# Counting stage in quarters with contiguous one-hots, and less TensorE work in the graph layers

### What does this kernel compute?

```python
edge_index = jnp.stack([src, dst])
x = _layernorm(x + _L0_gnn_ref(x, W, attn, src, dst), axis=-1)             # attention, 4 heads of 64
x = _layernorm(x + _L1_gnn_ref(x, edge_index, edge_weight, ...), axis=-1)  # 3 layers
x = _layernorm(x + _L2_gnn_ref(x, src, dst, edge_weight, W, b), axis=-1)
x = _layernorm(x + _L3_gnn_ref(x, edge_attr_8, W, b, edge_index), axis=-1)

def _L1_gnn_ref(...):
    h = x @ W_in + b_in
    for l in range(3):
        msgs = edge_weight[:, None] * h[col]
        pooled = jax.ops.segment_sum(msgs, row, num_segments=3125) + h
        hid = jax.nn.relu(_bn_train(pooled @ W1[l] + b1[l], g1[l], be1[l]))
        rep = hid @ W2[l] + b2[l]
        h = jax.nn.relu(_bn_train(rep, g_out[l], b_out[l]))
    return h
```

### What does the change do?

- The loads of the edge list are split into 112 partitions and 15, and the last, partial partition is loaded by GpSimd's queue.
- The counting works in quarters of 104 columns instead of halves of 208. The high one-hots of both halves and the low ones of the second half are laid out with the numbers of one edge next to each other, by a tensor_tensor comparison with an iota row; the low ones of the first half keep their layout. The matmul's operands trade places.
- The store of the edge list is awaited only ahead of the loads that read it, two stages on.
- In the next stage the z products come ahead of the counting of uses.
- In the layers the last chunk of columns ends at node 3,125 (309 columns in place of 384), and in layers 1 and 2 VectorE adds the node's own features, which lie in xT, as it takes the sums out of PSUM.

```diff
@@ -189,10 +193,11 @@
         key_f = sb("key_f", [P, EC], F32, pre)
         high_b = sb("high_of_node", [P, EC], BF16, pre)
         low_b = sb("low_of_node", [P, EC], BF16, pre)
-        of_high = [flat(t[:, :, :]).bitcast(BF16)[:, 0:HIGH * CPH].rearrange("p (n c) -> p n c", c=CPH) for t in (big, x)]
+        of_high = [flat(t[:, :, :]).bitcast(BF16)[:, 0:HIGH * CPH].rearrange("p (c n) -> p c n", n=HIGH) for t in (big, x)]
+        iota_b = sb("iota_b", [P, LOW], BF16, pre)
         of_low = [flat(acc[:, :, :]).bitcast(BF16)[:, 0:LOW * CPH].rearrange("p (n c) -> p n c", c=CPH),
-                  sb("low_one_hots", [P, LOW, CPH], BF16, pre)]
-        by_low = sb("count_by_low", [LOW, HIGH], F32, pre)
+                  sb("low_one_hots", [P, CPH, LOW], BF16, pre)]
+        by_high = sb("count_by_high", [HIGH, LOW], F32, pre)
         counts = sb("counts", [P, NT], F32, pre)
         first_row = sb("first_row", [P, NT], F32, pre)
         tile_total = sb("tile_total", [P, NT], F32, pre)
...
@@ -237,24 +242,23 @@
             return step
 
         with ExitStack() as ps, stage(
-            "s_cleared", "s_keys", "s_edges", "s_table", "s_const", "s_pool", "s_chain", "s_dve", "s_pe", "s_rest", "s_marked",
-        ) as ((s_cleared, s_keys, s_edges, s_table, s_const, s_pool, s_chain, s_dve, s_pe, s_rest, s_marked), block):
+            "s_cleared", "s_keys", "s_last_key", "s_edges", "s_last", "s_table", "s_const", "s_pool", "s_chain", "s_dve", "s_pe", "s_rest", "s_marked",
+        ) as ((s_cleared, s_keys, s_last_key, s_edges, s_last, s_table, s_const, s_pool, s_chain, s_dve, s_pe, s_rest, s_marked), block):
             sums = ps.enter_context(nc.psum_tensor("sums", [P, 1], F32))
-            by_number = ps.enter_context(nc.psum_tensor("by_number", [LOW, HIGH], F32))
+            by_number = ps.enter_context(nc.psum_tensor("by_number", [HIGH, LOW], F32))
             by_node = ps.enter_context(nc.psum_tensor("by_node", [P, NT], F32))
             by_tile = ps.enter_context(nc.psum_tensor("by_tile", [P, 2, NT], F32))
             heads = w_sb[:, :, 0:HZ].rearrange("p k (h o) -> p k h o", h=H)
 
             def load(engine, name, to, first, landed):
 
-                left = ETAIL - first
-                whole = left // EVEN * EVEN
-                e = EFULL * EC + first
-                engine.dma_start(to[0:EFULL, :], A[name][first:e].rearrange("(p c) -> p c", c=EC)).then_inc(landed, 16)
-                engine.dma_start(to[EFULL:EFULL + 1, 0:whole].rearrange("p (a c) -> p a c", a=EVEN),
-                                 A[name][e:e + whole].rearrange("(p a c) -> p a c", p=1, a=EVEN)).then_inc(landed, 16)
-                engine.dma_start(to[EFULL:EFULL + 1, whole:left],
-                                 A[name][e + whole:E].rearrange("(p c) -> p c", p=1)).then_inc(landed, 16)
+                for p0, p1 in ((0, EVEN), (EVEN, EFULL)):
+                    engine.dma_start(to[p0:p1, :], A[name][p0 * EC + first:p1 * EC + first].rearrange("(p c) -> p c", c=EC)).then_inc(landed, 16)
+
+            def load_rest(engine, name, to, first, landed):
+
+                engine.dma_start(to[EFULL:EFULL + 1, 0:ETAIL - first],
+                                 A[name][EFULL * EC + first:E].rearrange("(p c) -> p c", p=1)).then_inc(landed, 16)
 
             @block.scalar
             def _(act):
...
@@ -289,6 +293,8 @@
 
             @block.gpsimd
             def _(pool):
+                pool.wait_ge(s_cleared, 1)
+                load_rest(pool, "dst", key_dst, 0, s_last_key)
                 nc.gpsimd.memset(a_diag[:, :, :], 0.0).then_inc(s_pool, 1)
                 nc.gpsimd.memset(xT[:, :, N:NPAD], 0.0).then_inc(s_pool, 1)
                 nc.gpsimd.memset(ident[:, :], 0.0).then_inc(s_pool, 1)
...
@@ -305,6 +311,9 @@
                                allow_small_or_imprecise_dtypes=True).then_inc(s_pool, 1)
                 nc.gpsimd.iota(home[:, :], [[P, NT]], P * EC, channel_multiplier=1,
                                allow_small_or_imprecise_dtypes=True).then_inc(s_pool, 1)
+                load_rest(pool, "src", key_src, 0, s_last)
+                load_rest(pool, "dst", key_next, 1, s_last)
+                load_rest(pool, "edge_weight", weight, 0, s_last)
                 pool.wait_ge(s_pool, 10)
                 nc.gpsimd.affine_select(out=ident[:, :], in_=ident[:, :], compare_op=ALU.not_equal, fill=1.0,
                                         base=0, pattern=[[-1, P]], channel_multiplier=1).then_inc(s_const, 1)
...
@@ -324,25 +333,40 @@
                 last(nc.vector.memset(every[:, :], 1.0))
                 last(nc.vector.memset(every_b[:, :], 1.0))
                 last(nc.vector.memset(eps[:, :], LN_EPS))
-                dve.wait_ge(s_keys, 48)
+                dve.wait_ge(s_keys, 32)
+                dve.wait_ge(s_last_key, 16)
+                dve.wait_ge(s_pool, 5)
+                last(nc.vector.tensor_copy(iota_b[:, :], iota[:, 0:LOW]))
                 last(nc.vector.tensor_copy(key_f[:, :], key_dst[:, :]))
                 last.step(nc.vector.tensor_scalar(part[:, :], key_dst[:, :], LOW.bit_length() - 1, None, ALU.logical_shift_right))
                 last(nc.vector.tensor_copy(high_b[:, :], part[:, :]))
                 last.step(nc.vector.scalar_tensor_tensor(low_b[:, :], part[:, :], -float(LOW), key_dst[:, :], ALU.mult, ALU.add))
-                for k in range(HALVES):
-                    cols = slice(k * CPH, (k + 1) * CPH)
-                    for of, number, count in ((of_high[k], high_b, HIGH), (of_low[k], low_b, LOW)):
-                        for n in range(count):
-                            ins = nc.vector.tensor_scalar(of[:, n, :], number[:, cols], float(n), None, ALU.is_equal)
-                        ins.then_inc(s_marked, 1)
-                dve.wait_ge(s_edges, 144)
+                def each(cols, count):
+                    return cols.rearrange("p (c a) -> p c a", a=1).broadcast_to([P, CPP, count])
+
+                def numbers(count):
+                    return iota_b[:, 0:count].rearrange("p (a n) -> p a n", a=1).broadcast_to([P, CPP, count])
+
+                for k in range(PARTS):
+                    cols, half = slice(k * CPP, (k + 1) * CPP), k * HALVES // PARTS
+                    mine = slice(k * CPP - half * CPH, (k + 1) * CPP - half * CPH)
+                    if half == 0:
+                        for n in range(LOW):
+                            ins = nc.vector.tensor_scalar(of_low[0][:, n, mine], low_b[:, cols], float(n), None, ALU.is_equal)
+                    else:
+                        ins = nc.vector.tensor_tensor(of_low[1][:, mine, :], each(low_b[:, cols], LOW), numbers(LOW), ALU.is_equal)
+                    ins.then_inc(s_marked, 1)
+                    nc.vector.tensor_tensor(of_high[half][:, mine, :], each(high_b[:, cols], HIGH), numbers(HIGH),
+                                            ALU.is_equal).then_inc(s_marked, 1)
+                dve.wait_ge(s_edges, 96)
+                dve.wait_ge(s_last, 48)
                 last.step(nc.vector.tensor_tensor(term[:, 0, :], key_next[:, :], key_dst[:, :], ALU.is_lt))
                 last.step(nc.vector.reduce_sum(jumps[:, :], term[:, 0, :], AX.X))
                 records(last, key_dst, key_src, rec_dst)
                 step = exchange(dve, s_dve, s_pe)
                 step()
                 last(nc.vector.tensor_copy(unordered[:, :], sums[:, 0:1]))
-                last.step(nc.vector.tensor_copy(by_low[:, :], by_number[:, :]))
+                last.step(nc.vector.tensor_copy(by_high[:, :], by_number[:, :]))
                 dve.wait_ge(s_const, 2)
                 step()
                 last.step(nc.vector.tensor_copy(counts[:, :], by_node[:, :]))
...
@@ -359,16 +383,17 @@
 
             @block.tensor
             def _(pe):
-                for k in range(HALVES):
-                    pe.wait_ge(s_marked, 2 * k + 2)
-                    for c in range(CPH):
-                        nc.tensor.matmul(by_number[:, :], of_low[k][:, :, c], of_high[k][:, :, c],
-                                         start=k + c == 0, stop=k == HALVES - 1 and c == CPH - 1)
+                for c in range(EC):
+                    if c % CPP == 0:
+                        pe.wait_ge(s_marked, 2 * (c // CPP) + 2)
+                    k, i = c // CPH, c % CPH
+                    nc.tensor.matmul(by_number[:, :], of_high[k][:, i, :], of_low[0][:, :, i] if k == 0 else of_low[1][:, i, :],
+                                     start=c == 0, stop=c == EC - 1)
                 pe.wait_ge(s_dve, 1)
                 nc.tensor.matmul(sums[:, 0:1], every[:, :], jumps[:, :], start=True, stop=True).then_inc(s_pe, 1)
                 pe.wait_ge(s_dve, 2)
                 for odd in range(2):
-                    last = nc.tensor.matmul(by_node[odd * LOW:(odd + 1) * LOW, :], ident[0:LOW, 0:LOW], by_low[:, odd::2],
+                    last = nc.tensor.matmul(by_node[odd * LOW:(odd + 1) * LOW, :], by_high[:, :], ident[0:HIGH, odd:HIGH:2],
```

(57 more changed lines are left out.)

### What did one profiled run look like?

One profiled execution on the slowest core, in us unless ns is written; L12 is line 12 of the kernel. 1 busy time (PEld: TensorE's weight loads), 2 busy tenths in 40 slices (PEclk: granted clock), 3 DMA queues, 4 the chain that ended last, 5 costly groups with the idle time before them and its releaser, 6 DMA issues. The chain is left out here.

```text
span 3528.7 us, 43546 instructions
## 1 busy us (share of the span) xinstructions
PE 2835.5 (80%) x8778; PEld 1564.7 (44%) x8778; DVE 1609.7 (46%) x5005; ACT 1009.8 (29%) x2889; POOL 1295.0 (37%) x1396
## 2 busy tenths in 40 slices
PE   5679999935676766899999989998899977677663
PEld 5454444413333334445544554454555643333331
DVE  4269999984676667000110020003321254455556
ACT  0156666615666665000210030003311140000002
POOL 0347777736777773100010000000000006777773
PEclk9989999967776667999999999999999986666766
DMA  1335555524333331533333323340333303333332
GB/s 62 91 95 160 166 167 167 163 72 130 106 106 106 106 106 49 191 130 123 108 129 126 124 96 134 123 131 3 121 123 106 121 23 101 104 105 105 104 105 83
DMA packets 283602, 394.53 MB, mean 112 GB/s; under 512 B 50641, under 2 KB 198715, under 8 KB 283067
## 3 DMA queue, kind: packets, MB, share of 16 engines
q1 hardware_dynamic: 195632, 252.35, 21.7%
q0 software_dynamic: 58176, 119.09, 12.6%
q10 hardware_dynamic: 29640, 21.33, 1.9%
HBM read 296.59 MB, written 96.02 MB: 111 GB/s over the span
## 5 line engine op out<-in xcount | busy, mean ns | idle before, releaser
L503 POOL DMA_INDIRECT gathered_sums<-node_table,src_of_use x440 | 417.9, 950 | 1274.2 <-PEq L509 1140.4
L1098 PE MATMUL dense<-adj_tiles,acc 128*128 128x512 f32 (+1 forms) x2100 | 811.2, 548 | 7.5 <-DMA adj_tiles<-adjacency 7.5
L1098 PEld LDWEIGHTS dense<-adj_tiles,acc 128*128 128x128 f32 x2100 | 399.5, 190 | 414.0 <-issue 288.5
L515 PE MATMUL total_g<-gathered_sums,select_sums 128*128 128x256 f32 x880 | 389.6, 565 | 171.6 <-DVE select_sums L523 86.6
L976 PE MATMUL adj<-pick_lo,pick_hi 128*128 128x200 f32 x1632 | 468.8, 372 | 55.0 <-ACT pick_hi L961 10.9
L1654 PE MATMUL total<-gathered,select 128*128 128x260 f32 x880 | 371.2, 545 | 166.1 <-DVE gathered L1669 79.8
L1631 POOL DMA_INDIRECT gathered<-z_table,src_of_use x440 | 419.1, 952 | 191.2 <-issue 87.8
L1005 POOL DMA_INDIRECT big<-src_scores,big x416 | 393.6, 946 | 166.3 <-issue 125.9
L1188 DVE COPY xT<-dense 128x512 f32<-128x512 f32 (+1 forms) x42 | 26.4, 628 | 857.5 <-PE dense L1104 857.5
L1615 ACT ACTIVATE gathered<-gathered,xT 128x65 f32<-128x65 f32 x1320 | 361.9, 339 | 185.8 <-DMA gathered<-z_table,src_of_use 182.3
L976 PEld LDWEIGHTS adj<-pick_lo,pick_hi 128*128 128x128 f32 x1632 | 248.1, 190 | 276.1 <-issue 254.2
(11 more groups left out here) (271 smaller groups left out, 2192.3 us busy)
## 6 DMA issues: line engine op xcount, KB each, us to landing
adj_tiles<-adjacency SPq DMA_DIRECT2D x60, 1280.0 KB
adjacency<-run SPq DMA_DIRECT2D x612, 100.0 KB
adj_tiles<-adjacency SPq DMA_DIRECT2D x45, 960.0 KB
rows_of_matrix<-adjacency SPq DMA_DIRECT2D x20, 1280.0 KB
adjacency<-run ACTq DMA_DIRECT2D x204, 100.0 KB
rows_of_matrix<-adjacency SPq DMA_DIRECT2D x15, 960.0 KB
gathered<-z_table,src_of_use POOLq DMA_INDIRECT x440, 2.8
gathered_sums<-node_table,src_of_use POOLq DMA_INDIRECT x440, 2.7
```

The source lines that it names most:

```text
L503: pool.indirect_dma_start(gathered[:, u % RING, 0:D], None, node_d, bass.IndirectOffsetOnAxis(ap=src_of_use[:, u:u + 1], axis=0)).then_inc ...
L515: nc.tensor.matmul(total[r % SUMS][:, 0:D], select[:, r, :], gathered[:, r, 0:D], start=True, stop=True).then_inc(s_sum, 1)
L1098: last = nc.tensor.matmul(sums[(j % 2) * KC + f][:, 0:n], acc[:, t, f * P:(f + 1) * P], a_buf[:, k % ABUF, t % TSET, 0:n], start=t == 0, s ...
```

### How fast was the old version?

| what | us |
|---|---|
| time, median of 3 (range) | 3528.56 (3526.67 to 3528.78) |
| profiled execution, its span | 3530.41, 3528.7 |
| first stage, until the next stage's first transpose | 0 to 115.9 |
| next stage, until the first operation of the one behind it | 115.9 to 172.7 |
| in it: GpSimd's 25 score scatters | 136.2 to 168.4 |
| in it: counting matmuls; VectorE's tail behind them | 118.4 to 132.4; 132.7 to 139.0 |
| the three layers (TensorE busy, granted clock) | 1428 to 2416 (966.9, 0.99) |
| busy over the whole span: PE, DVE, ACT, POOL | 2835.5, 1609.7, 1009.8, 1295.0 |

### What was predicted before the run?

It took TensorE's matmuls, then VectorE after the change, to bound the first stage, z products the next, TensorE the layers. Gains 37 + 3 + 10 + 43.6 = 94 us gave 3435 us, range 3412 to 3460.

### Faster or slower?

Faster: a run takes 2.8% less time than it did.

| | before | after |
|---|---|---|
| time, median (range), us | 3528.67 (3526.67 to 3531.76) | 3430.88 (3430.18 to 3433.78) |
| ratio, 95% interval | | 0.9724 (0.9707 to 0.9741) |
| span of the profiled execution, us | 3528.7 | 3428.5 |
| clock granted over the span | 0.863 | 0.861 |

What follows compares the result with a forecast made beforehand.

Steps and rivals of the forecast that it cites:

- Keys: First stage: loads split into 112 even rows and 15 others bring the keys near 9 us instead of 21.6.
- VectorE becomes the bound: First stage: VectorE's marking of one-hots needs about 47 us and sets the pace in place of TensorE's matmuls.
- TensorE keeps up: First stage: loading contiguous weights, TensorE follows VectorE's marking and ends near 67 us; gain 37 us.
- the 9 us: First stage: how far behind VectorE's end TensorE was expected to end its counting matmuls.
- Its fallback: First stage: if the matmuls stay at 161 ns, it gives only 15 us and the kernel takes 3456 us.
- First stage in all: First stage: 37 us from keys and counting, plus about 3 from the list store that isn't awaited.
- Next stage: Stage after the first: z products pace GpSimd's scatters and start 14 us sooner; counting and VectorE's 6 us tail follow; gain 10 us.
- Layers: TensorE-bound layers: 300 instructions lose 75 columns, 19 us; 200 identity instructions go, 24.6 us; 43.6 us in all.
- The clock: Layers, 988 us long: granted 0.90 in place of 0.99, they would cost 95 us more, giving 3530 us.

### Why the prediction came close, and where its steps were off

**Main cause.** Of the 100.2 us between the two profiled spans, 46.5 come from the first stage (its successor starts at 69.4 us in place of 115.9): the keys are there 14.4 us sooner, the counting then takes 54.9 us in place of 82.5, and 4.5 us go behind it. 40.8 come from the three layers, where TensorE has fewer columns and fewer instructions to pass; 8.7 come from the order of the stage behind the first. The median fell from 3528.67 to 3430.88 us, 97.8 us, where 94 were forecast.

**Keys.** The forecast was that splitting the load into 112 even partitions and 15 brings the keys near 9 us. They ended VectorE's wait at 7.2 us, in place of 21.6. With the old loads put back alone (127 partitions at once, and the last partition on the same queues) the wait lasted to 21.9 us and the kernel took 3443.82 us, 12.9 more; the two halves of that edit were not run apart. Before, all transfers together moved about 24 GB/s while the keys came in; after, 260 to 339 GB/s. At 24 GB/s the two large loads that went first, 206.4 KB each, take 17.2 us by estimate, and the wait was 17.3: the large transfers account for it. The Trainium skill, in DMA: Bandwidth & Descriptors, section on why a DMA increments its semaphore by 16, says that a transfer from SyncE's or ScalarE's queue over 127 partitions is put on a single DMA engine, one over 128 or 96 on sixteen. By that rule the 112 partitions go to sixteen as well, and the two rates agree with it in direction.

**VectorE becomes the bound: right, for the end of the stage.** The forecast had 47 us of marking, though its own terms (6.3 and 5.5 us for each of two quarters, 7 and 5.5 for each of the others) add up to 48.6; it took 48.4 (8.9 to 57.4 us), with 5.6 and 7.1 us for the contiguous operations, forecast as 5.5 and 7. With the first half made contiguous as well, TensorE waited 7 to 8 us ahead of each of the last three quarters, the counting ended 2.7 us later, and the kernel took 3430.93 us in its one run: a faster TensorE pass is worth nothing there.

**TensorE keeps up: only in the end.** The forecast read the 161 ns of a counting matmul as the price of strided weights and strided moving columns together, expected that contiguous weights let it keep up, and put its end 9 us behind VectorE's, at 67 us. Three things differ; the 9 us is the term of the stage that was mis-sized most. In the first half it took 127.5 ns, 13.3 us a quarter against 11.8 to 12.5 us of VectorE's, and fell behind. In the second half it took 46 ns, caught up, waited 5.5 us, and ended 4.8 us behind VectorE, at 62.1. And the stride of the weights alone made the 161 ns: with the operands back in their old places, 64 strided columns of weights with contiguous moving columns took 161 ns again. That is 2.5 ns a column of weights; the changed kernel's first half has contiguous weights, and its 64 strided moving columns cost 2.0 ns each, 127.5 ns. With 50 strided columns of weights and 64 strided moving ones it was 127.5 ns too, which fits the longer of the two prices (50 at 2.5 is 126, 64 at 2.0 is 128), not their sum. Each price per column is read at one width, 64, so a fixed part in it is not told apart. All these passes ran at a granted clock of 1.00.

The forecast also overlooked that the change trades the operands. Its fallback, a first stage at 161 ns per matmul and a kernel of 3456 us (its terms add up to 3457), is not what the old layout gives: with every one-hot at a stride again the kernel took 3443.18 us, 12.3 more, because the traded operands pass in 127.5 ns even at a stride. From the old kernel with its keys moved to 7.2 us (counting would end at 89.7) to that one (73.0) the gain of 16.7 us is the faster matmul, 416 times 33.5 ns or 13.9 us, and a start 2.9 us sooner, by quarters. The layout then brings 10.9 us more, until VectorE stops it. The steps overlap: with contiguous one-hots in the second half, trading the operands back cost 0.3 us at the counting's end and nothing in the total (3431.0 us in one run).

**First stage in all.** Forecast 37 us for keys and counting, and 3 for the store that isn't awaited. It gave 42.0 us (the counting ends at 62.1, not 67), and the idle time ahead of the next stage's first transpose fell from 9.1 to 5.3 us, 3.8. The remaining 0.7 us came from the short chain between. The store alone was not put back; what shows its part is the distance from its issue to the next stage, 5.6 us before and 1.8 after.

**Next stage: close, for another reason.** Forecast 10 us, since the z products would start 14 us sooner, less about 4 us because the counting and VectorE's tail now come behind them. It gave 8.7 (56.8 to 48.1 us), and with the old order alone the kernel took 3439.6 us, 8.7 more. The start did come 14.4 us sooner, for the products and for the first scatter. But the forecast took the products for what paces the scatters, and they don't: a tile's product takes 0.96 us, a scatter comes every 1.26 us in both kernels, so GpSimd sets their pace itself. Nor did the tail end the stage: it was through at 110.5 us, the scatters at 113.4. What took back 5.7 of the 14.4 us was the scatters themselves, a first one of 5.8 us in place of 1.7 (4.1 us) and three of 1.8, 1.8 and 1.3 us in place of 1.0 while VectorE's tail ran (2.0 us together; before, a single later one had taken 1.2 us). In the run with the first half contiguous none of them was slow, the scatters ended at 110.0 us, and there VectorE's tail (to 113.2) did end the stage, which took 43.6 us, 13.2 less than before. So the term was 1.3 us too large, and that it came so close is luck: a stall that the forecast did not have stood in for the tail that it had.

**Layers: two terms, one of them mis-sized.** The 75 columns of the last chunk that fall away were priced at 19 us; the last chunk went from 32.41 to 26.16 us, 18.75 us in three layers. The 200 instructions by which TensorE multiplied with the identity in layers 1 and 2, and whose work VectorE's addition took over, were priced by their share of the group's busy time, 24.6 us. They cost 22.2: with them put back alone, layers 1 and 2 each grew by 11.1 us from the first to behind the last product with the adjacency, and the kernel took 3451.35 us, 20.5 more; behind these products the two layers were 0.6 and 0.8 us shorter in that execution, and so was the untouched layer 0, by 0.6 us. Busy time counts the start of each group, which overlaps the end of the matmul ahead; sixteen of them are busy 1.95 us and push the next chunk back by 1.78 us. VectorE's addition cost nothing, as forecast: in the changed kernel the chunks follow each other without a gap on TensorE.

**The clock.** The strongest danger named was a lower granted clock in the layers. It was 0.98 over the three layers in both kernels, and did not enter. The stretch that the forecast used for it, 1428 to 2416 us, leaves out the last 48.5 us of the third layer; and 0.90 in place of 0.99 over its 988 us makes 98.8 us, not 95.

That the sum is good to 4 us of the median is in part luck, with misses on both sides. Against the marks of the two spans the first stage gave 6.5 us more than forecast, the next stage 1.3 less and the layers 2.8 less; 3.4 us more were gained ahead of the layers and 0.7 behind them, which were not forecast. The stretch from the end of the next stage to the layers took 1255.7 us before and 1252.3 after; in the six runs that put back or changed one part it lay anywhere between 1250.2 and 1255.0 us, so the 3.4 us may be no effect of the change. The two profiled spans differ by 2.4 us more than the medians do.

### What carries over to other kernels?

When one engine is made faster, find the operand that sets its pace, and stop where the other engine becomes the bound: here one of the four one-hot arrays could stay at a stride, and laying it out contiguously too gained nothing. Price an instruction that is removed from a dense stream by its distance from start to start, not by its busy time. For a transfer on the critical path look at the achieved GB/s ahead of the size: here loads of 112 and 15 partitions in place of 127, with the last row on a queue of its own, were worth 13 us.

### What did the runs show of the hardware that was not expected?

- For bf16 operands 416 bytes apart, TensorE took 2.5 ns for each column of weights (64: 161 ns, whether the moving operand was strided or not) and 2.0 ns for each moving column (64: 127.5 ns with contiguous weights of 50). The granted clock was 1.00 in all of these. Contiguous on both sides it took 41 to 53 ns, and the granted clock does not order these: 53 ns both at 1.00 and at 0.53, 43 ns at 0.69. The Trainium skill, in SBUF — State Buffer, in a note of the section on the DMA port swizzle, says that accesses pay a penalty when each crosses to a new line of 16 bytes, eight bf16 values; these measurements agree in direction. The prices per column hold for this stride and this width alone.
- After TensorE had waited for VectorE, its granted clock was lower (1.00 is 2.4 GHz, 0.50 is 1.2 GHz; a figure between them is a mean of both): in the changed kernel 1.00 in the first three quarters, which have no wait between them, and 0.63 in the last, after 5.5 us idle; with all one-hots contiguous 1.00, 0.69, 0.60 and 0.53 in the four quarters, with 7 to 8 us idle ahead of each of the last three. In the run without such a gap (the operands in their old places) it was 1.00 to the end.
- GpSimd's first scatter took 5.8 us in the changed kernel and in four of the other runs, and in all five it ended 0.9 to 1.0 us behind the last of the sixteen marking operations that VectorE ran beside it (81.1 and 80.2 us in the changed kernel). With the old order of work it came behind those operations and took 1.6 us. That looks like a wait for VectorE; but in the run with the first half contiguous it took 1.7 us and ended 3.5 us ahead of the last of them, with VectorE just as busy. What decides it is open.
